# Blocked attention: flags multiplied into the partial values on GpSimd, rows of tops by transfer, first output last

**Profiler page.** The page is one execution under the profiler, slowest core; times in us unless marked ns, Lnnn a source line. Parts: engine busy times, 40 slices in busy tenths (PEclk is TensorE's granted clock), DMA queues, the critical chain, the costliest instruction groups (busy, mean ns, idle before and its releaser), DMA issues. The chain is left out here.

```text
span 2151.1 us, 43345 instructions
## 1 busy us (share of the span) xinstructions
PE 1741.6 (81%) x17443; PEld 992.5 (46%) x17443; DVE 1443.6 (67%) x2804; ACT 1034.5 (48%) x1918; POOL 162.3 (8%) x143
## 2 busy tenths in 40 slices
PE   4535689999997499974689999999685788886998
PEld 2414344444443366652245545555452444444665
DVE  5788556656663677787987788760348888734666
ACT  4223256646664222231487788788220566572221
POOL 0000002101212200031000000000222000000000
PEclk9767889999998599976799999999786799996999
DMA  1000000000000000028000000000108100000001
GB/s 39 1 0 0 29 1 1 1 1 1 1 1 1 8 16 21 18 85 177 1 2 2 2 2 2 2 2 3 37 28 197 21 2 2 2 2 8 22 18 31
DMA packets 32101, 42.60 MB, mean 20 GB/s; under 512 B 3876, under 2 KB 23608, under 8 KB 31800
## 3 DMA queue, kind: packets, MB, share of 16 engines
q1 hardware_dynamic: 31928, 40.13, 7.5%
HBM read 26.49 MB, written 13.63 MB: 19 GB/s over the span
## 5 line engine op out<-in xcount | busy, mean ns | idle before, releaser
L2562 DVE TENSOR_REDUCE blm_tops<-psum 128x16 f32<-128x1024 f32 x256 | 301.6, 1220 | 50.9 <-PE psum L2328 50.2
L2482 ACT ACTIVATE blm_e<-psum 128x512 f32<-128x512 f32 x512 | 271.1, 603 | 34.7 <-PE psum L2358 34.0
L982 ACT ACTIVATE wide_e<-psum,wide_minus_top 128x1024 f32<-128x1024 f32 x128 | 143.2, 1119 | 135.2 <-DVE wide_minus_top L1070 135.2
L1865 ACT ACTIVATE cau_e<-psum 128x512 f32<-128x512 f32 (+1 forms) x320 | 160.5, 555 | 85.4 <-PE psum L1772 61.7
L1896 DVE TENSOR_REDUCE cau_tops<-psum 128x2 f32<-128x1024 f32 (+1 forms) x192 | 174.0, 953 | 22.8 <-PE psum L1744 11.6
L1070 DVE TENSOR_REDUCE wide_minus_top<-psum 128x1 f32<-128x1024 f32 x128 | 150.8, 1220 | 54.8 <-PE psum L886 54.8
L439 DVE SCALAR_TENSOR_TENSOR x_res<-psum,moe_comb,x_res 128x128 f32<-128x128 f32 x528 | 148.6, 345 | 37.1 <-PE psum L382 35.9
L886 PE MATMUL psum<-wide_kt,wide_qt 64*128 64x512 f32 x512 | 153.7, 658 | 23.8 <-ACT wide_e L982 13.2
L382 PEld LDWEIGHTS psum<-moe_w,moe_prod 128*128 128x128 f32 x1056 | 138.6, 192 | 62.4 <-issue 62.1
L1075 DVE COPY wide_et<-psum 128x512 f32<-128x512 f32 x128 | 88.5, 692 | 91.8 <-PE psum L902 88.4
L392 PE MATMUL psum<-x_norm_t,moe_w 128*128 128x512 f32 x264 | 138.1, 606 | 9.5 <-DMA moe_w<-in_l3f_weights_dram 8.7
(11 more groups left out here) (349 smaller groups left out, 2909.2 us busy)
## 6 DMA issues: line engine op xcount, KB each, us to landing
moe_w<-in_l1f_weights_dram SPq DMA_DIRECT2D x17, 193.5 KB, 2.3
rows_blk<-blk_ut SPq DMA_DIRECT2D x8, 384.0 KB, 5.0
rows_rot<-rot_parts SPq DMA_DIRECT2D x8, 384.0 KB, 4.7
moe_w<-in_l3f_weights_dram SPq DMA_DIRECT2D x16, 192.0 KB, 2.3
rows_blk<-blk_ut SPq DMA_DIRECT2D x8, 256.0 KB, 4.9
blk_q_stack<-rows_blk SPq DMA_DIRECT2D x8, 256.0 KB, 9.3
blk_k_stack<-rows_blk SPq DMA_DIRECT2D x8, 256.0 KB, 11.9
rows_rot<-rot_parts SPq DMA_DIRECT2D x8, 256.0 KB, 4.9
```

The lines of the kernel that those rows point to most:

```text
L982: act.activation(e[h][:, :, :], score_ps(T, h), ACT.Exp, bias=minus_top[:, T, h:h + 1], accum_out=l[:, T, h:h + 1]).then_inc(exp_ready, 1)
L1865: act.activation(out[:, 0:width], second_ps[(unit + h) % 3][:, 0:width], ACT.Exp, scale=SCALE).then_inc(exp_done, 1)
L2482: act.activation(out, shared("exp", n, x, h), ACT.Exp, scale=SCALE).then_inc(exp_done, 1)
L2562: dve.tensor_reduce(tops[:, 2 * p:2 * p + 2, t, lo // BLK:(lo + BANK) // BLK], src.rearrange("p h (b j) -> p h b j", j=BLK), AX.X, ALU.max ...
```

**Timings so far.**

| what | value |
|---|---|
| median of 3 runs | 2154.8 us (2152.25 to 2159.75) |
| profiled execution: own time, span | 2152.91 us, 2151.1 us |
| TensorE busy, whole span | 1741.6 us (81%) |
| VectorE busy, whole span | 1443.6 us (67%) |
| ScalarE busy, whole span | 1034.5 us (48%) |
| GpSimd busy, whole span | 162.3 us (8%) |
| from 1200 to 1250 us of the span: TensorE, VectorE, ScalarE, GpSimd busy | 45.24, 40.97, 39.87, 1.96 us |
| granted TensorE clock, 1100 to 1500 us | 1.00 |

**Computes.**

```python
def _L2_attn_ref(x, wq, wk, wv, wo):       # here 2 sequences of 1024, 16 heads of 8, blocks of 64
    q, k, v = (proj(wq), proj(wk), proj(wv))
    ...
    scores = jnp.einsum('bhid,bhjd->bhij', q, k) * SCALE
    scores = jnp.where(full_mask, scores, -jnp.inf)
    attn = jax.nn.softmax(scores, axis=-1)
    block_max = attn.reshape(b, NH, nb, BS, nb, BS).max(axis=(3, 5))
    smask = block_max > THRESH
    sfull = jnp.broadcast_to(smask[:, :, :, None, :, None], ...).reshape(b, NH, s, s) | eye
    attn = jnp.where(sfull, attn, 0.0)
    out = jnp.einsum('bhij,bhjd->bhid', attn, v)
    return out.transpose(0, 2, 1, 3).reshape(b, s, NH * D) @ wo.T
```

**Modification.** The selection's stationary side is now the fixed table `dims`, and the flags are multiplied into `blk_ut` in place, a quarter (2048 elements a partition) at a time: on GpSimd, but for the last quad's quarters 2 and 3, which VectorE does. The rows of tops are copied once, all 128 partitions, to a staging tile by VectorE, and two transfers put them in their places. The output of the first sequence moves from the sixth quad to the eighth. Steps are shifted.

```diff
-    ahead, rows_at, near_at = 14, 22, 24
+    ahead, rows_at, near_at = 14, 22, 23
-    per_step = [0 if x in (8, 20, 21, 22) else 2 if x in (3, 25, 28, 31) else 1 for x in range(steps)]
-    chain_at = {("lsum", 0): 35, ("lsum", 1): 37, ("expand", 0): 45, ("sel", 0): 49, ("sel", 1): 53}
-    ring_at = {"lq": 39, "counts": 42, "turn": 57}
-    turn_at, project_at = (27, 28), (29, 30)
+    per_step = [0 if x in (8, 20, 21, 22, 26) else 2 if x in (3, 16, 25, 28, 30) else 1 for x in range(steps)]
+    chain_at = {("lsum", 0): 35, ("lsum", 1): 37, ("expand", 0): 45, ("sel", 0): 50, ("sel", 1): 55}
+    ring_at = {"lq": 39, "counts": 42, "turn": 58}
+    turn_at, project_at = (27, 29), (28, 30)
...
+        staged = c.xt[:, SEQ:2 * SEQ].bitcast(BF16).rearrange("p (a i) -> p a i", a=2)
...
+        def keep_flagged(eng, n, iq, ready):
+            flags = kept[:, :].rearrange("p (x b o) -> p x b o", b=NBLK, o=1)[:, :, 4 * iq:4 * iq + 4, :]
+            part = ut[(4 * n + iq) % quarters][:, :, :, :].rearrange("p h s (b i) -> p (h s) b i", i=BLK)
+            eng.tensor_tensor(part, part, flags.to_broadcast([P, 8, 4, BLK]), ALU.mult).then_inc(ready, 1)
...
-            if n == quads_per_batch + 1:
+            if n == QUADS - 1:
                 items += [("over", 0, g) for g in range(2) if turn_at[g] == x]
                 items += [("project", 0, g) for g in range(2) if project_at[g] == x]
...
             load_rows(sp, scratch, (q_stack, k_stack), written, stacked, 1)
+            for n in range(QUADS):
+                sp.wait_ge(taken, at_ring["tops", n] + 1)
+                for h in range(2):
+                    sp.dma_start(out=q_stack[top_rows(h), 2 * n:2 * n + 2, :], in_=staged[top_rows(h), :, :]).then_inc(
+                        second_rows, 16)
...
                 if i >= 2:
                     pe.wait_ge(taken, i - 1)
-                    if i - 2 in tops_at:
-                        pe.wait_ge(rows_act, 2 * tops_at[i - 2] + 2)
...
                 if x == 0:
-                    pe.wait_ge(taken, at_ring["tops", n] + 1)
-                    pe.wait_ge(rows_act, 2 * n + 2)
+                    pe.wait_ge(second_rows, 32 * (n + 1))
...
             def select(av_ps, n, half):
-                pe.wait_ge(sel_ready, n + 1)
-                pe.wait_ge(av_taken, at_av["av", n, 15] + 1)
-                for i in range(8):
-                    qb = 8 * half + i
-                    src = ut[(4 * n + qb // 4) % quarters]
+                if n == QUADS - 1 and half:
+                    pe.wait_ge(sel_last, 2)
+                else:
+                    pe.wait_ge(sel_ready, 4 * n + 2 * half + 2)
+                for i in range(2):
+                    src = ut[(4 * n + 2 * half + i) % quarters]
                     for s in range(2):
                         for h4 in range(4):
-                            mm = pe.matmul(av_ps[32 * h4:32 * h4 + DH, i * BLK:(i + 1) * BLK],
-                                           sel[:, (2 * h4 + s) * NBLK + qb, :],
-                                           src[:, h4, s, qb % 4 * BLK:(qb % 4 + 1) * BLK], start=s == 0, stop=s == 1)
+                            mm = pe.matmul(av_ps[32 * h4:32 * h4 + DH, i * 2 * P:(i + 1) * 2 * P], dims,
+                                           src[:, h4, s, :], start=s == 0, stop=s == 1)
...
-            def copy_rows(n, p):                                  # ScalarE
-                i = at_ring["tops", n]
-                act.wait_ge(given, i + 1)
-                act.copy(q_stack[top_rows(1), 2 * n + p, :],
-                         first_ps[i % 2][top_rows(1), p, :].bitcast(BF16)).then_inc(rows_act, 1)
...
                 pool.wait_ge(av_taken, at_av["expand", n, 0] + 1)
-                if n:
-                    pool.wait_ge(av_given, at_av["sel", n - 1, 1] + 1)
-                every = [P, 8 * NBLK, DH]
-                pool.tensor_tensor(sel[:, :, :], kept[:, :].rearrange("p (x o) -> p x o", o=1).to_broadcast(every),
-                                   dims.rearrange("p (o d) -> p o d", o=1).to_broadcast(every), ALU.mult).then_inc(sel_ready, 1)
+                for iq in range(2 if n == QUADS - 1 else 4):
+                    keep_flagged(pool, n, iq, sel_ready)
...
-            def copy_rows(n):                                     # VectorE
+            def stage_rows(n):
                 src = serve("tops", n)
-                dve.tensor_copy(q_stack[top_rows(0), 2 * n:2 * n + 2, :],
-                                src[top_rows(0), :, :].bitcast(BF16)).then_inc(taken, 1)
+                wait_from(dve, second_rows, 32 * n)
+                dve.tensor_copy(staged, src.bitcast(BF16)).then_inc(taken, 1)
...
                 elif what == "counts":
                     keeps(n)
+                    if n == QUADS - 1:
+                        dve.wait_ge(av_taken, at_av["expand", n, 0] + 1)
+                        for iq in range(2, 4):
+                            keep_flagged(dve, n, iq, sel_last)
```

More of the change, by code:

```diff
@@ L2177, in blocked_attention @@
         o, wide = c.xn, c.xt[:, 0:SEQ]
-        sel = c.xt[:, SEQ:2 * SEQ].rearrange("p (x d) -> p x d", d=DH)
+        staged = c.xt[:, SEQ:2 * SEQ].bitcast(BF16).rearrange("p (a i) -> p a i", a=2)
         e = [sb(f"e{k}", [P, 2, 4, 2 * P]) for k in range(3)]
@@ L2194, in blocked_attention @@
         setup, given, taken, av_given, av_taken = (sem(x) for x in ("setup", "given", "taken", "av_given", "av_taken"))
-        top_step, rows_act, near_exp, post, keep_ready, sel_ready = (
+        top_step, second_rows, near_exp, post, keep_ready, sel_ready = (
             sem(x) for x in ("top_step", "rows_act", "near", "post", "keep", "sel"))
-        s2_done, exp_done = sem("s2"), sem("exp")
+        s2_done, exp_done, sel_last = sem("s2"), sem("exp"), sem("sel_last")
         TOP_STEPS, POST = 13, 10
@@ L2287, in shared @@
             return shared_ps[turn_of[user] % 4]
-        tops_at = {i: item[1] for item, i in at_ring.items() if item[0] == "tops"}
         @block.sync
@@ L2504, in take @@
                 elif what == "expand":
-                    wait_from(act, sel_ready, n)
+                    wait_from(act, sel_ready, 4 * n)
                     act.copy(kept[:, :], av_ps[:, 0:8 * NBLK]).then_inc(av_taken, 1)
@@ L2509, in take @@
                     act.copy(wide[:, half * BANK:(half + 1) * BANK], av_ps).then_inc(av_taken, 1)
-            for p in range(2):
-                copy_rows(0, p)
             near(0)
@@ L2519, in _ @@
                     exponentials(n, x)
-                    if n + 1 < QUADS and x in (rows_at, rows_at + 1):
-                        copy_rows(n + 1, x - rows_at)
                     if n + 1 < QUADS and x == near_at:
@@ L2669, in _ @@
                 if u == per_quad + 1:
-                    copy_rows(0)
+                    stage_rows(0)
             for n in range(QUADS):
@@ L2675, in _ @@
                     if tops_of_step(n, x):
-                        copy_rows(n + 1)
+                        stage_rows(n + 1)
                     for item in ring_of_step(n, x):
```

**Predicted.** TensorE was taken as busiest, feeding VectorE through two buffers in program order, so whatever holds VectorE soon holds TensorE. Gains of some 18 us against losses of 35 us: net +17 on 2154.8, forecast 2172 us, between 2140 and 2195 us.

**Effect.** New time over old: 1.0268, so slower.

| | before | after |
|---|---|---|
| median | 2156.24 us (2152.25 to 2159.75, 4 runs) | 2212.51 us (2210.58 to 2218.08, 4 runs) |
| ratio to before | | 1.0268, 95% interval 1.0245 to 1.0291 |
| span of the profiled execution | 2151.1 us | 2210.1 us |
| flags to flags, a middle quad | 59.0 us | 67.2 us |
| last flags to the end of the stage | 15.3 us | 25.7 us |

The kernel became 56 us slower. "Flags to flags" is the time between ScalarE's copies of the flags of one quad and of the next (`blm_kept`, the seven intervals sum to 387.0 us before and 436.1 us after); the end of the stage is the first instruction of the next one. So 49 of the 59 us of the span lie between the first flags and the last, and 10 us behind them.

What follows compares the result with a forecast made beforehand.

Steps and rivals of the forecast that it cites:

- The step that failed: VectorE's chain of tops inside GpSimd's product window: may lose 8 us, TensorE passes on 3 to 4; six quads, 20 us.
- Late flags: First half of the selection, seven quads: about 2 us waiting for GpSimd's flags in each, half absorbed, 7 us lost.
- The tail: End of the stage: GpSimd's two products and VectorE's two, taking turns, replace 1.95 us on the path; about 8 us more.
- The gains: Over the stage: fewer selection instructions, no waiting for ScalarE's copies of tops, first output moved; together some 18 us.
- The waiting for ScalarE's copies of the rows: TensorE stood 10.1 us waiting for ScalarE's copies of the tops; nearly all of that goes.
- Fewer instructions of the selection: Selection's 1792 matmuls take the shape of the sums, which need 448: 5 us gained over the stage.
- The first output at the end: First output moved to the idle end of VectorE: perhaps 3 us gained.
- 35 of losses: Sum of late flags 7 us, chain of tops 20 us over six quads, and tail about 8 us.
- The factor with which the loss reaches TensorE: Chain of tops, six quads: of 8 us VectorE may lose, TensorE passes on 3 to 4.

**Why the prediction was right about the way and wrong about the size.**

**The main cause.** GpSimd's products read and write SBUF, and while one runs, VectorE's operations with two inputs in SBUF, its small casts and its tensor-scalar operations stand still. The chain of tops (thirteen small operations of VectorE that turn a quad's block maxima into each query's top) falls among the products in six quads and went from 4.2 to 11.6 us. TensorE's first pass waits behind it. With fills of a spare tile in place of GpSimd's products, ten for each product, which keep it nearly as busy and the flags as late but read nothing from SBUF, the chain took 4.9 us and the kernel 2168.4 us instead of 2212.5: the shutting out costs 44 us of the 56. The Trainium skill says the same in "SBUF — State Buffer", section "Who interferes with whom": VectorE and GpSimd share a pair of SBUF ports, and the one that comes second blocks fully until the other's instruction ends. The trace agrees: a cast of 32 elements a partition took 3.58 us and ended with GpSimd's product.

**The step that failed** is "it may lose 8 us, of which TensorE passes on 3 to 4. Six quads: 20 us." VectorE lost 7.4 us in the chain, near the 8 forecast. But TensorE passed on all of it and more: 8.5 us a middle quad (67.2 us from flags to flags with the products, 58.7 with fills), and 44 us in all. I had counted on VectorE's idle time to absorb half. It can't, because the room between the two engines was already used up. That room is two buffers, two units of VectorE's work of 1.2 us each, and TensorE's order is fixed. With GpSimd's products cut to one element, so that nothing holds the chain up, TensorE already stood 1.35 us behind the chain of 4.2 us. So 7.4 us more in the chain came through whole: 1.35 + 7.4, less the 1.1 us that TensorE had just stood for its flags, makes 7.65, and it stood 7.64 us in one piece. Over the ten microseconds that hold the end of this stop and the work behind it the granted clock was 0.56, the lower level of 1.2 GHz for most of them, and sixteen matmuls took 1.93 us instead of 1.07. From the first flags to the last TensorE was busy 361.7 us with the products and 351.9 with fills, for the same matmuls. A stop in one piece thus cost more than its length; the sum had no term for it.

**Late flags.** Forecast: "about 2 us of waiting in each of seven quads, half of it absorbed, 7 us". TensorE stood 1.1 to 1.3 us for its flags in each of six quads and 2.5 us in the seventh, and products of one element were worth 10 us over fills (7.3 us by the intervals from flags to flags), so the size held roughly. How it is spread didn't: the five middle quads grew by only 0.6 us or less, and 6.0 of the 7.3 us lie in the last two intervals. A product kept GpSimd for 3.6 us, or 4.1 where it had to wait for VectorE, and 3.9 had been forecast.

**The tail.** Forecast "about 8 us more", measured 10.4 us (15.3 to 25.7 us from the last flags to the end of the stage). The mechanism was the one forecast: the two engines took turns instead of sharing. The size depends on TensorE's clock behind its stop of 7.9 us: with the same four products, in the kernel whose other quads had products of one element, the second half of the selection took 1.91 us instead of 3.60, and the tail 21.6 us. Why the clock came back sooner there, no run shows.

**The gains.** "Some 18 us" were forecast from three parts. The waiting for ScalarE's copies of the rows, 10 us: right, the rows by transfer alone made the kernel before 10 us faster (2143.5 us, ratio 0.9955). Fewer instructions of the selection, 5 us: not seen. With products of one element the quads took 58.1 us, with the old selection and its own order of steps and rows by transfer 57.0, and over the seven intervals 383.5 us stand against 376.9; the selection's matmuls are busy 26.9 us instead of 28.5 in seven quads. What grew is TensorE's waiting for VectorE's maxima in the first pass, 22.1 us instead of 9.4, with 1.3 us behind each chain of tops. That speaks for the moved steps, but selection and steps weren't tried apart. The first output at the end, 3 us: nothing. Its quad became 3 us shorter (62.6 to 59.5 us, beside quads that changed by 1) and the last interval, to which it went, 3.7 us longer (37.0 to 40.7): TensorE has as much to do for it there.

**The sum.** Forecast: 18 us of gains against 35 of losses. Measured: 44 us for the shutting out, 10 for the late flags, and 2158.6 - 2156.2 = 2 us for all the rest (4 us against the kernel before as it ran beside it, 2154.65 us), in which the 10 us of the rows are used up by the longer tail (6 us with products of one element) and by some 7 us in the quads. The forecast of 2172 us had the way and the mechanism right and was 40 us short, outside its range. The factor with which the loss reaches TensorE is 24 us of that (44 instead of 20). Another 12 us lie in the gains and the tail: together they were to make the kernel 10 us faster, and the rest came to 2 us more. The late flags make 3 us. With the factor alone put right the forecast would have been 2196 us; the gains that didn't come are a second miss.

**What to carry to other kernels.**

Before work goes to GpSimd, list which operations of VectorE will fall beside it: here reductions, from SBUF and from PSUM, went on unharmed, while pairs of SBUF inputs, casts and tensor-scalar operations waited for whole instructions, and cutting GpSimd's products in four only brought more waits (2211.9 us instead of 2212.5). And ask how much of the room between the two engines is still free, not how idle the engine is on average: here two buffers lay between them, TensorE already stood 1.35 us behind the undisturbed chain, and 7.4 us of delay arrived undiminished and, in one piece, cost TensorE's clock as well.

**What the runs showed of the hardware.**

- Beside a product of GpSimd (128x2048, 3.6 us), a reduction from SBUF (128x512) kept its 0.69 us and one from PSUM its 1.2 us. Shut out were products and sums with two SBUF inputs (a 0.21 us operation took 2.79), and, which I had not expected, an fp32 to bf16 cast of 32 elements a partition (0.25 us, took 3.58). With the products cut in four, single-input tensor-scalar operations waited too (0.18 us, took 0.96).
- The two take turns. VectorE, once shut out, goes next when GpSimd's instruction ends, even with more of GpSimd's queued; GpSimd then goes before VectorE's next one. Sixteen short products beside the chain took 17.1 us where four long ones took 14.8, and the same four long ones 14.35 us with the chain moved out of their way.
- Beside fills, which only write, two-input operations kept their 0.21 and 0.69 us, while two of the three casts went from 0.25 to 0.45 us and two tensor-scalar operations together from 0.38 to 0.69. The Trainium skill, "SBUF — State Buffer", section "Who interferes with whom", has it so: an operation with two SBUF inputs meets only a GpSimd instruction that reads SBUF, while one in a 2-port mode, which copies, casts and tensor-scalar operations can enter, meets any.
- Fills of 128x256 took 0.31 us each on GpSimd, but came 0.37 us apart when each waited for the one before.
